# Local attention's scores computed head by head on small parts of the array, and half of the keys' rotary sum on GpSimd

### What is the reference?

```python
HEADS, DIM_HEAD, WINDOW, DEPTH = 16, 64, 32, 6          # x: 1 x 2048 x 128, float32

def rotate_half(x):
    x1, x2 = jnp.split(x, 2, -1)
    return jnp.concatenate([-x2, x1], -1)

def local_attention(q, k, v):                            # windows of 32 queries, each sees 64 keys
    ...
    bk2, bv2 = (look(bk), look(bv))                      # the window before and its own
    ...
    sim = jnp.einsum('bhwie,bhwje->bhwij', bq, bk2) * QK_SCALE
    sim = jnp.where(mask, -jnp.finfo(sim.dtype).max, sim)
    attn = jax.nn.softmax(sim, -1)
    out = jnp.einsum('bhwij,bhwje->bhwie', attn, bv2)

def attn_layer(x, Wqkv, qs, ksc, Wo):
    q, k, v = jnp.split(x @ Wqkv, 3, -1)                 # then in heads
    q = l2norm(q) * qs
    k = l2norm(k) * ksc
    ...
    q = q * cos * scale + rotate_half(q) * sin * scale
    k = k * cos * inv + rotate_half(k) * sin * inv
    out = local_attention(q, k, v)
    return out @ Wo

x0 = x + _layernorm(attn(_layernorm(x)))                 # full causal attention, 16 heads of 8
x = _layernorm(x0)
for i in range(DEPTH):
    x = attn_layer(shift_tokens(x), Wqkv[i], q_scale[i], k_scale[i], Wo[i]) + x
    x = ffn_layer(shift_tokens(x), ...) + x
x = x0 + _layernorm(x)
```

### What was edited?

In the layers, the scores of a pair of heads are no longer one product with a block-diagonal tile. Each head has its own product of 64 rows (its dimension) by 32 columns (one window's queries), 64 products per tile instead of 32, and four windows' rows go to the four groups of 32 output partitions. The two heads of a pair lie in the two halves of the rows and write to different PSUM banks. The queries are copied once, densely, into `qt`. The order of the groups in `sb` is another one, and `ptbd`, `take_pt` and `values` follow it. The waits for queries, keys and halo stand between the two mask products now, and not behind both. The sum of the two rotary products of the keys is split: VectorE adds heads 0 to 7, and GpSimd heads 8 to 15 one slot later, after its power function and before its table; the turn of the keys waits for both.

```diff
@@ -865,8 +865,8 @@
         w_loaded = layer_loaded
         wo_sb = outer_sb("wo_sb", [P, PAIRS, P])
         qk_scales = outer_sb("qk_scales", [P, DEPTH, 4, DIM_HEAD])
-        qbd = outer_sb("qbd", [P, PAIRS, NW, 2, WINDOW])
-        ptbd = outer_sb("ptbd", [P, PAIRS, 2, 2, 2 * WINDOW])
+        qt = outer_sb("qt", [P, PAIRS, P])
+        ptbd = outer_sb("ptbd", [P, PAIRS, 2 * 2, 2, WINDOW])
         kt = [outer_sb(f"kt{s}", [P, PAIRS, KW]) for s in range(2)]
         v_even = [outer_sb(f"v_even{s}", [P, INNER]) for s in range(2)]
 
@@ -930,7 +930,7 @@
             squared, copied, summed, normed = (per(x, 2) for x in ("squared", "copied", "summed", "normed"))
             clamped, rsqrted, v_made = sem2("clamped"), sem2("rsqrted"), sem2("v_made")
             cos_done, sin_done = per("cos_done", 2), per("sin_done", 2)
-            added = per("added", 2)
+            added, added_late = per("added", 2), sem2("added_late")
             turn_full, turn_taken = per("wturn_full", 2), per("wturn_taken", 2)
             halo_made, odd_made = sem2("halo_made"), sem2("odd_made")
             sc_full, sc_max, sc_taken, exped, den_made, rden_made, prob_made = (
@@ -963,7 +963,7 @@
 
             COUNT0 = 6
             ahead = {
-                "gpsimd": (tabled, rsqrted, *sin_done, f_rstd),
+                "gpsimd": (added_late, tabled, rsqrted, *sin_done, f_rstd),
                 "vector": (*added, *summed, clamped, *normed, *cos_done, sc_max, sc_taken, den_made, rden_made, prob_made,
                            z_made, f_stats, f_mv, f_eps, f_bias, *hid_made),
                 "scalar": (shifted, halo_made, *squared, *copied, v_made, *turn_taken, exped, pt_taken, pv_taken,
@@ -1155,7 +1155,16 @@
                         g.wait_ge(normed[p], done(n))
                         g.wait_ge(tabled, done(n))
                         g.wait_ge(added[p], done(n - 1))
+                        if p == 1:
+                            g.wait_ge(added_late, done(n - 1))
                         sine_product(g, p, s)
+
+                    def add_late_keys(n):
+                        g.wait_ge(cos_done[1], done(n))
+                        g.wait_ge(sin_done[1], done(n))
+                        heads = slice(HEADS // 2, HEADS)
+                        g.tensor_tensor(prod_c[1][:, heads, :], prod_c[1][:, heads, :], prod_s[1][:, heads, :],
+                                        ALU.add).then_inc(added_late, 1)
 
                     def ffn_power(f):
                         g.wait_ge(f_eps, done(f))
@@ -1172,6 +1181,8 @@
                                 late_power1(g, 0)
                             if k == 3 and 1 in fed:
                                 ffn_power(ffn_count(l, c, 1))
+                            if 1 in on:
+                                add_late_keys(n - 1)
                             if 0 in on:
                                 make_table(n, l, tile_at(c, k, 0), parity(k, 0))
                                 sines(n, 1, parity(k, 0))
@@ -1181,7 +1192,6 @@
 
                     g.memset(kt[1][:], 0.0).then_inc(inits, 1)
                     g.memset(v_even[1][:], 0.0).then_inc(inits, 1)
-                    g.memset(qbd[:], 0.0).then_inc(inits, 1)
                     g.memset(ptbd[:], 0.0).then_inc(inits, 1)
                     g.wait_ge(consts_loaded, 16 * CONSTS)
                     run_slots(g, chunk)
@@ -1223,7 +1233,9 @@
                     def add_products(n, p):
                         v.wait_ge(cos_done[p], done(n))
                         v.wait_ge(sin_done[p], done(n))
-                        v.tensor_tensor(prod_c[p][:], prod_c[p][:], prod_s[p][:], ALU.add).then_inc(added[p], 1)
+                        heads = slice(0, HEADS if p == 0 else HEADS // 2)
+                        v.tensor_tensor(prod_c[p][:, heads, :], prod_c[p][:, heads, :], prod_s[p][:, heads, :],
+                                        ALU.add).then_inc(added[p], 1)
 
                     def soft_in(n):
                         v.wait_ge(sc_full, done(n))
@@ -1381,11 +1393,7 @@
                     def take_q(n):
                         a.wait_ge(turn_full[0], done(n))
                         a.wait_ge(sc_full, done(n - 1))
-                        for h in range(2):
-                            rows = slice(h * half, (h + 1) * half)
-                            last = a.activation(qbd[rows, :, :, h, :],
-                                                tb[rows, :].rearrange("p (a w q) -> p a w q", a=PAIRS, w=NW), ACT.Copy)
-                        last.then_inc(turn_taken[0], 1)
+                        a.activation(qt[:], tb[:].rearrange("p (a t) -> p a t", a=PAIRS), ACT.Copy).then_inc(turn_taken[0], 1)
 
                     def take_k(n, s):
                         a.wait_ge(turn_full[1], done(n))
@@ -1410,8 +1418,8 @@
                         a.wait_ge(pv_full, done(n - 1))
                         for w in range(2):
                             rows = slice(w * half, (w + 1) * half)
-                            last = a.activation(ptbd[rows, :, :, w, :],
-                                                ub[rows, :].rearrange("p (a g q) -> p a g q", a=PAIRS, g=2), ACT.Copy)
+                            last = a.activation(ptbd[rows, :, :, w, :].rearrange("p a e q -> p (a e) q"),
+                                                ub[rows, :].rearrange("p (e q) -> p e q", q=WINDOW), ACT.Copy)
                         last.then_inc(pt_taken, 1)
 
                     def take_o(n):
@@ -1451,7 +1459,7 @@
                         for k, on in enumerate(live):
                             n = count_of(l, c, k)
                             if joins(l, c) and k == 1:
-                                a.wait_ge(inits, 4)
+                                a.wait_ge(inits, 3)
                             if 0 in on:
                                 shift_tile(n, l, c, tile_at(c, k, 0), k)
                             if 3 in on:
@@ -1510,6 +1518,8 @@
                     def turn_qk(n, p):
 
                         pe.wait_ge(added[p], done(n))
+                        if p == 1:
+                            pe.wait_ge(added_late, done(n))
                         pe.wait_ge(*((turn_taken[0], done(n)) if p == 1 else (turn_taken[1], done(n - 1))))
                         for a in range(PAIRS):
                             last = pe.transpose(tb[:, a * P:(a + 1) * P],
@@ -1520,21 +1530,26 @@
                         pe.wait_ge(sc_taken, done(n - 1))
                         which = 0 if first else 1
                         for r in range(2):
+                            if r == 1:
+                                for p in range(2):
+                                    pe.wait_ge(turn_taken[p], done(n))
+                                pe.wait_ge(halo_made, done(n))
                             pe.matmul(sb_[:, r * BANK:(r + 1) * BANK], ident_bf[:],
                                       wmask[:, which:which + 1, :].broadcast_to([P, BANK // P, P]),
                                       start=True, stop=False, skip_group_check=True)
-                        for p in range(2):
-                            pe.wait_ge(turn_taken[p], done(n))
-                        pe.wait_ge(halo_made, done(n))
-                        for pair in range(PAIRS):
-                            for g in range(2):
-                                for w in range(2):
-                                    win = 2 * w + g
-                                    col = (2 * pair + w) * 2 * WINDOW
-                                    last = pe.matmul(sb_[64 * g:64 * g + 64, col:col + 2 * WINDOW],
-                                                     qbd[:, pair, win, :, :].rearrange("p h q -> p (h q)"),
-                                                     kt[s][:, pair, win * WINDOW:win * WINDOW + 2 * WINDOW],
-                                                     start=False, stop=True, skip_group_check=True)
+
+                        for a in range(PAIRS // 2):
+                            for w in range(2):
+                                for g in range(2):
+                                    for e in range(2):
+                                        win, pair, row = 2 * w + g, 2 * a + e, (2 * g + e) * WINDOW
+                                        for h in range(2):
+                                            dims = slice(64 * h, 64 * h + 64)
+                                            col = h * BANK + (2 * a + w) * 2 * WINDOW
+                                            last = pe.matmul(sb_[row:row + WINDOW, col:col + 2 * WINDOW],
+                                                             qt[dims, pair, win * WINDOW:(win + 1) * WINDOW],
+                                                             kt[s][dims, pair, win * WINDOW:win * WINDOW + 2 * WINDOW],
+                                                             start=False, stop=True, skip_group_check=True)
                         last.then_inc(sc_full, 1)
 
                     def turn_probs(n):
```

(2 more changed lines are left out.)

### What does the profiler show before the change?

The page is one execution under the profiler, slowest core; times in us unless marked ns, Lnnn a source line. Parts: engine busy times, 40 slices in busy tenths (PEclk is TensorE's granted clock), DMA queues, the critical chain, the costliest instruction groups (busy, mean ns, idle before and its releaser), DMA issues. The chain is left out here.

```text
span 2195.8 us, 54297 instructions
## 1 busy us (share of the span) xinstructions
PE 2109.6 (96%) x21396; PEld 1306.9 (60%) x21396; DVE 1943.7 (89%) x2648; ACT 1763.6 (80%) x2142; POOL 1152.2 (52%) x507
## 2 busy tenths in 40 slices
PE   7999999995999999999999999999999999999996
PEld 3333333323666666666666666666676666666663
DVE  7899999535999999999999999999999999999984
ACT  2455656784889999899998899988999989998873
POOL 2100000005767666676676676666766667666650
PEclk8999999998999999999999999999999999999998
DMA  5011200000111111111111111111111111111111
GB/s 149 25 34 34 82 6 7 2 1 25 40 40 38 51 46 34 44 37 49 50 37 43 30 49 56 34 40 30 58 50 37 34 34 55 49 40 32 40 31 29
DMA packets 54961, 87.98 MB, mean 40 GB/s; under 512 B 16373, under 2 KB 37683, under 8 KB 54707
## 3 DMA queue, kind: packets, MB, share of 16 engines
q1 hardware_dynamic: 54707, 84.46, 13.8%
HBM read 29.51 MB, written 4.19 MB: 15 GB/s over the span
## 5 line engine op out<-in xcount | busy, mean ns | idle before, releaser
L1056 POOL TENSOR_TENSOR prod_s<-qk_n,tab 128x1024 f32<-128x1024 f32 x192 | 450.4, 2367 | 506.7 <-DVE qk_n L1212 506.7
L1506 PE MATMUL pj<-wqkv_sb,xs 128*128 128x512 f32 x1152 | 568.2, 616 | 9.8 <-ACT xs L1361 4.7
L1151 POOL TENSOR_TENSOR rnorm<-ssum,minus_half 128x32 f32<-128x32 f32 x96 | 521.2, 5430 | 9.2 <-issue 7.5
L705 ACT ACTIVATE probs<-st 128x1024 f32<-128x1024 f32 (+3 forms) x320 | 273.7, 894 | 170.4 <-PE st L792 89.7
L625 DVE TENSOR_REDUCE mpart<-sc 128x1 f32<-128x512 f32 (+3 forms) x560 | 337.4, 668 | 32.3 <-PE sc L770 16.1
L1506 PEld LDWEIGHTS pj<-wqkv_sb,xs 128*128 128x128 f32 x1152 | 196.9, 191 | 169.6 <-issue 156.5
L1219 DVE TENSOR_TENSOR prod_c<-qk_n,tab 128x1024 f32<-128x1024 f32 x192 | 234.6, 1222 | 4.0 <-POOL tab L1144 0.7
L1226 DVE TENSOR_TENSOR prod_c<-prod_c,prod_s 128x1024 f32<-128x1024 f32 x192 | 234.8, 1223 | 3.3
L1200 DVE TENSOR_REDUCE ssum<-squares 128x16 f32<-128x1024 f32 x192 | 224.7, 1211 | 4.0 <-ACT squares L1372 4.0
L1515 PEld LDWEIGHTS tb<-ident,prod_c 128*128 128x128 f32 x1536 | 176.1, 141 | 84.7 <-issue 84.5
L1372 ACT ACTIVATE squares<-pj 128x1024 f32<-128x1024 f32 x192 | 196.7, 1024 | 28.2 <-PE pj L1506 25.9
(11 more groups left out here) (159 smaller groups left out, 3782.2 us busy)
## 6 DMA issues: line engine op xcount, KB each, us to landing
v_odd<-v_even SPq DMA_DIRECT2D x96, 384.0 KB, 3.5
v_odd<-v_even SPq DMA_DIRECT2D x96, 128.0 KB, 3.4
wqkv_sb<-in_L_ffn_Wqkv_dram SPq DMA_DIRECT2D x18, 512.0 KB, 3.7
q_rows<-q_parts SPq DMA_DIRECT2D x48, 96.0 KB
k_rows<-k_parts SPq DMA_DIRECT2D x9, 384.0 KB
wo_sb<-in_L_ffn_Wo_dram SPq DMA_DIRECT2D x6, 512.0 KB, 4.1
rot<-const_rot_dram SPq DMA_DIRECT2D x1, 2048.0 KB, 11.5
w_sb<-in_L_ffn_W_dram SPq DMA_DIRECT2D x6, 341.0 KB
```

The costliest lines, as they stand in the source:

```text
L705: a.activation(probs[n % 2][:, 2 * r:2 * r + 2, off:BANK], st_bank[r][:, :, off:BANK], ACT.Exp, scale=float(DK) ** -0.5).then_inc(exp_done ...
L1056: eng.tensor_tensor(dst[:, :, ::-1, :], src, table.broadcast_to([P, HEADS, 2, DIM_HEAD // 2]), ALU.mult).then_inc(sin_done[p], 1)
L1151: g.tensor_tensor(rnorm[:].rearrange("p k h -> p (k h)"), ssum[:].rearrange("p k h -> p (k h)"), minus_half[:, 0:2 * HEADS], ALU.pow).then ...
L1506: last = pe.matmul(pj[:, r * BANK:(r + 1) * BANK], xs[s][:], wqkv_sb[:, cols], start=True, stop=True)
```

### How long did it take before?

| | before |
|---|---|
| time, median of 3 (lowest to highest) | 2200.58 us (2197.61 to 2202.32) |
| the profiled execution: its time, its span | 2197.67 us, 2195.8 us |
| TensorE busy (matmul) | 2109.6 us, 96% |
| VectorE busy | 1943.7 us, 89% |
| ScalarE busy | 1763.6 us, 80% |
| GpSimd busy | 1152.2 us, 52% |
| scores `sb<-kt,qbd`, L1534 | 6144 records, 205.9 us, 225 ns of one |
| TensorE clock granted | 0.985 of full |

### What was expected?

The prediction took TensorE's own stream in the six layers to bound the kernel. From 2200 us it took 58 for shorter scores and added 10 for GpSimd's late addition: 2152 us, range 2100 to 2235.

### What happened to the run time?

The edit cost 1.1% of the run time.

The kernel after takes 2222.84 us (median of 4, 2221.05 to 2226.58) against 2199.1 us before: the ratio is 1.0109, with a 95% interval of 1.0089 to 1.0128. The profiled execution has a span of 2219.9 us, 24.1 us more than before.

The account below looks back on a forecast made before the run.

Parts of the forecast that it names:

- the late addition: GpSimd's sum of key heads 8 to 15: up to 0.9 us late in every fourth tile, half counted, adding 10 us.
- What bounds the kernel: In the six layers TensorE sets the pace, busy 397.05 of 400 us, waiting for nobody; only its own stream counts.
- ScalarE's copy of the turned queries: In the layers, one copy of the queries instead of two saves ScalarE 1.0 us per tile, off the path.
- The scores' burst: TensorE's scores per tile: 128 records on eight array parts, about 11 ns apart, take 1.5 us instead of 2.13.
- The strongest counter-case: Score records can't start sooner than 30 ns apart: scores 3.9 us, kernel about 2375 us; slower overall given 0.31.
- The gain from it: Shorter scores on TensorE save 0.6 us per tile; over 96 tiles that gives 58 us.
- GpSimd's side of the forecast: The 1.2 us addition, behind the power and the feed-forward's power, ends at about 1106.9.
- TensorE's side: TensorE turned the keys at 1106.04, so GpSimd's addition would be up to 0.9 us late in every fourth tile.
- The sum: Whole kernel: 2200 - 58 + 10 = 2152 us, range 2100 to 2235; faster 0.57, same 0.12, slower 0.31.

### Why was the prediction wrong: half of the gain arrived, and the late addition cost five times its price?

The kernel became 1.1% slower, 2222.8 us for 2199.1, where 2152 us had been forecast. The main cause is the late addition, GpSimd's sum of heads 8 to 15 of the keys. TensorE must wait for it before it can turn (transpose) the keys, and stands idle for about 2 us in every fourth tile. Without that addition on GpSimd, and with the new scores, the kernel took 2168.9 us.

**What bounds the kernel: right for the most part.** The prediction said that TensorE's own stream sets the pace in the layers (397.05 of 400 us busy before) and that it waits for nobody. With 1.9 us of extra TensorE work put into one of four tiles, ahead of the slot with the wait, the time rose by 52 us, 2.15 us for each. But TensorE did wait: 0.44 us in every fourth tile for ScalarE's copy of the turned queries, 10.7 us from 600 to 2100 us. The change makes that copy shorter (1.02 us for 2.05), and the prediction put this off the path. The period of a tile was 16.9 us, not about 16.7; the sum doesn't use it.

**The scores' burst: right.** The step was that eight parts of the array at once would bring 128 short records into about 1.5 us, where 64 took 2.13 us. It is 1.48 us in the kernel after. With a record's own time of 0.22 us taken off, 127 starts fill 1.26 us, 9.9 ns apart, for about 30 ns before. The forecast of about 11 ns had no row behind it, so it is partly luck that the size came out. The strongest counter-case, that records can't start sooner than 30 ns apart, is refuted; by its price of 2375 us it had lain far outside the stated range of 2100 to 2235. The Trainium skill, TensorE: Matmul & The Clock Gate, Part 3 (The mechanism), has matmuls on different tiles of the array start about 4 ns apart, and the same page, in Part 1 (Wait — 56ns, not 53.3ns?), a floor of about 25 ns between starts however short they are. The measured 9.9 ns over 128 pairs of weight load and matmul lies between; in this kernel the floor didn't hold across tiles of the array.

**The gain from it: mis-sized.** The prediction carried 0.6 us per tile to the end of the kernel, 58 us. With the change of the scores alone the kernel took 2168.9 us, 30.6 us less than before. The program repeats every four tiles, in four slots that differ. Three of them became 0.5 to 0.7 us shorter, and the third went from 17.93 to 18.08 us. There TensorE waits 0.53 us for the feed-forward's hidden values, where it had no wait before. From 600 to 2100 us the waits for the feed-forward add up to 20.3 us, and waits to which the trace gives no cause grew from 0.9 to 14.0 us. VectorE stood at 375.81 of 400 us before, and shares of a whole stretch didn't tell in which slot TensorE would run into another engine first.

**The late addition: the step that failed.** The prediction put it at 10 us: up to 0.9 us in every fourth tile, half of it counted. It costs 54 us: 2222.8 us with it and 2168.9 us without it, all else equal. On the old scores it costs 18 us (2217.9 us against 2199.5). So the two halves of the change are not additive: alone they give -31 and +18 us, together they give +24, 36 us more than their sum. What made the addition larger than its price:

- GpSimd's side of the forecast was right: the addition ends 7.6 us after its power began, as read off before. TensorE's side was not. The forecast took the start of the keys' turn as TensorE's arrival, 6.8 us after the power began (1099.27 to 1106.04). But TensorE had been free since 1105.60 and spent 0.44 us on the wait for the queries' copy. With the late addition on the old scores it was free as early as that, at 6.3 us, and waited 1.4 us on the mean, in every fourth tile; the forecast had counted half of 0.9.
- With the new scores and the shorter copy TensorE is there still earlier, 5.6 us after the power began in the slot shown (1110.65 to 1116.29), ahead even of the end of the feed-forward's power, and stands idle for 1.4 to 2.1 us, mostly 2.1. With VectorE doing that one tile's sum, the slot fell from 17.90 to 15.73 us and the kernel to 2190.9 us.
- Behind waits of about 2 us the granted clock falls to 0.50 (1.2 of 2.4 GHz) for some 3.4 us, in about every second period, and a projection of 1.88 us took 3.27. Clock rows from 600 to 1900 us add up to 15.4 us missing to full clock, and to 0.0 both before and with the scores alone. How much time the half clock costs stays open: transposes that filled the wait left 8.5 us missing, brought other waits, and took 9 us more.
- The other three tiles pay as well. With the fourth tile's sum on VectorE, 22 us remained to the kernel without any late addition. TensorE still waits for GpSimd's addition in it: 0.42 us in one other slot of each period, where the addition takes 1.62 us for its 1.26 beside a VectorE operation, and three times 2.3 to 4.4 us where the pipeline fills, with 6.8 us missing to full clock. How the rest of the 22 us divides was not separated.

**The sum.** The prediction had -58 and +10; the runs have -31 and, on top of it, +54. Both terms missed in the same direction, and the second decided the sign.

### What carries over to other kernels?

When work moves to an idle engine, look at its place in that engine's list, not at its share of busy time: the producer must be done before the tight engine arrives. Take as the arrival the end of that engine's work before, not the start of the next instruction, which may have had a wait of its own, and take it from the kernel with the gain already in it. A saving on an engine at 99% is worth its full size only until the next engine's chain binds, so go through the period slot by slot and ask in each which wait comes second. Time each half of a compound change alone: here one half was 1.4% faster and the other 0.8% slower, and together they were 1.1% slower, so that only the first was worth keeping.

### What did the runs show of the hardware?

A VectorE operation can be held until GpSimd's current one ends, and then costs GpSimd's time. In the kernel after, the bias operation on four columns starts at 1117.10 and ends at 1118.32 with GpSimd's addition (1118.30); its mean is 1.21 us over 1000 to 1400 us, for 0.52 before. Elsewhere in that kernel, an operation on 32 columns (begun at 1126.45) that took 0.18 us in the kernel before took 1.87 and ended with GpSimd's sine product. It goes both ways, as VectorE's and then GpSimd's rows of one slot show:

```profile
1152.91 2.04 DVE L1222 TENSOR_TENSOR qk_n<-yrow,rnorm 128x1024 f32<-128x1024 f32 x1
```

```profile
1152.25 1.63 POOL L1166 TENSOR_TENSOR prod_c<-prod_c,prod_s 128x512 f32<-128x512 f32 x1
1153.83 1.71 POOL L1144 TENSOR_TENSOR tab<-rot,qk_scales 128x256 f32<-128x256 f32 x1
```

The normalisation takes 2.04 us instead of 1.22, having begun behind the addition; the table that follows takes 1.71 us instead of 0.73, and ends 0.6 us after the normalisation does. The Trainium skill, SBUF — State Buffer, section SBUF: two separate sides, has VectorE and GpSimd share a pair of ports as an exclusive lock for a whole instruction, when VectorE reads two SBUF operands or runs in a two-port mode. The rows above agree. But GpSimd's power of 5.44 us (from 1110.65) held nobody back: VectorE's addition of two SBUF operands inside it took its ordinary 1.23 us at 1110.80, so not every GpSimd operation excludes VectorE for its whole length.

The idle stretches of about 2 us and the half clock behind them, on an engine that had been busy for hundreds of microseconds, were not expected either. Such a stretch doesn't bring the half clock each time: waits of 2.09 to 2.10 us at 709.9, 846.4 and 1392.4 in the kernel after left the clock full, and so did waits of 1.4 us on the mean, with the late addition on the old scores, from 600 to 1900 us.
